# Loading low-rank factors in three parts, a 128-row update for batch 1, and a last tile finished in two column halves

### What is the reference?

```python
# x: (32, 512, 512) fp32; u = v = factors: (32, 1, 512, 16); cond: (32, 512); W: (512, 512); fc_bias: (512,)
z1 = einsum('bfi,bir->bfr', x, v[:, 0]) / 512
z  = einsum('bfr,bor->bfo', z1, u[:, 0]) / 16
y  = einsum('bfi,oi->bfo', x, W) + fc_bias + z + cond[:, None, :]
out = x + gelu(y, approximate=False)
```

### Which lines change?

The factors of groups 1 to 7 were one transfer of 896 KB between the stacks of batches 1 and 2. Now only group 1's (128 KB) are loaded there; those of groups 2 to 7 follow the stack of batch 3, ahead of the load of x for batch 3. Batch 1's update multiplies all 128 rows of the stack instead of 64; VectorE clears the upper 64 rows at the start. Of the last batch, the last tile (`y3`) is finished in two halves of 256 columns: two GELUs, two additions, and two stores, the first issued by SyncE and the second by ScalarE.

```diff
+    LAST_PARTS = [(slice(CHUNKS - 1, CHUNKS), slice(n * EDGE, (n + 1) * EDGE)) for n in range(2)]
-        f_loaded = [sem("f_loaded_group0"), sem("f_loaded_rest")]
+        f_loaded = [sem("f_loaded_group0"), sem("f_loaded_group1"), sem("f_loaded_rest")]
+        stack_zeroed = sem("stack_zeroed")
...
+        def store(engine, t, j, part):
+            chunks, cols = part
+            engine.dma_start(batch_chunks(out_t, UNROLL * t + j, chunks)[:, :, cols],
+                             result[j % SLOTS][:, chunks, cols]).then_inc(stored[j % SLOTS], 16)
...  (SyncE)
             stack_factors(0, 1)
-            sp.dma_start(f_parts[:, 1:GROUPS, 2, :], factors[:, 1:GROUPS, :]).then_inc(f_loaded[1], 16)
+            sp.dma_start(f_parts[:, 1, 2, :], factors[:, 1, :]).then_inc(f_loaded[1], 16)
             stack_factors(0, 2)
             load_x(sp, 0, 2)
...
                 if is_first(t, j):
+                    sp.dma_start(f_parts[:, 2:GROUPS, 2, :], factors[:, 2:GROUPS, :]).then_inc(f_loaded[2], 16)
                     load_x(sp, 0, 3)
...
                 if is_last(t, j):
-                    parts[1:] = [slice(m, m + 1) for m in range(HALF, CHUNKS)]
+                    parts[1:] = [(slice(m, m + 1), whole_row) for m in range(HALF, CHUNKS - 1)] + [LAST_PARTS[0]]
...  (ScalarE)
+                columns = [slice(0, ROWS)]
+                if is_last(t, j) and m == CHUNKS - 1:
+                    columns = [cols for _, cols in LAST_PARTS]
+                for cols in columns:
+                    nc.scalar.activation(result[j % SLOTS][:, m, cols], y[m][:, cols], ACT.Gelu,
+                                         bias=bias[:, bass.ds(b * CHUNKS + m, 1)]).then_inc(gelu_ready, 1)
...
             groups(act, step)
+            act.wait_ge(result_ready, 2 * BATCHES + 2)
+            store(act, GROUPS - 1, UNROLL - 1, LAST_PARTS[1])
...  (VectorE)
             nc.vector.memset(f_first[TILE:P - RANK, :], 0.0).then_inc(f_first_zeroed, 1)
+            nc.vector.memset(f_stack[1][TILE:P, :, :].bitcast(fp32), 0.0).then_inc(stack_zeroed, 1)
...
             groups(dve, step)
-            for m in range(HALF, CHUNKS):
+            for m in range(HALF, CHUNKS - 1):
                 add_x(GROUPS - 1, UNROLL - 1, slice(m, m + 1))
+            for chunks, cols in LAST_PARTS:
+                add_x(GROUPS - 1, UNROLL - 1, chunks, cols)
...  (TensorE, rank_update)
+                if in_whole(t, j):
+                    pe.wait_ge(stack_zeroed, 1)
...
-                    rows = half_rows(0 if in_whole(t, j) else c % TILES)
+                    rows = slice(0, P) if in_whole(t, j) else half_rows(c % TILES)
```

More of the change, by code:

```diff
@@ L219, in step @@
                 if is_first(t, j):
+                    sp.dma_start(f_parts[:, 2:GROUPS, 2, :], factors[:, 2:GROUPS, :]).then_inc(f_loaded[2], 16)
                     load_x(sp, 0, 3)
-                parts = [slice(0, HALF), slice(HALF, CHUNKS)]
+                whole_row = slice(0, ROWS)
+                parts = [(slice(0, HALF), whole_row), (slice(HALF, CHUNKS), whole_row)]
                 if is_last(t, j):
-                    parts[1:] = [slice(m, m + 1) for m in range(HALF, CHUNKS)]
+                    parts[1:] = [(slice(m, m + 1), whole_row) for m in range(HALF, CHUNKS - 1)] + [LAST_PARTS[0]]
                 for n, part in enumerate(parts):
                     sp.wait_ge(result_ready, 2 * b + n + 1)
-                    sp.dma_start(batch_chunks(out_t, b, part),
-                                 result[j % SLOTS][:, part, :]).then_inc(stored[j % SLOTS], 16)
+                    store(sp, t, j, part)
                 if j == 0 and not last_group:
@@ L238, in _ @@
             sp.wait_ge(stored[0], 2 * 16 * BATCHES // SLOTS)
-            sp.wait_ge(stored[1], 2 * 16 * BATCHES // SLOTS + 16 * (HALF - 1))
+            sp.wait_ge(stored[1], 2 * 16 * BATCHES // SLOTS + 16 * HALF)
         @block.scalar
@@ L243, in split_factors @@
             def split_factors(t):
-                act.wait_ge(f_loaded[0 if isinstance(t, int) and t == 0 else 1], 16)
+                act.wait_ge(f_loaded[t if isinstance(t, int) and t < 2 else 2], 16)
                 nc.scalar.activation(f_parts[:, bass.ds(t, 1), 0, :].bitcast(fp32r),
@@ L292, in gelu @@
                     act.wait_ge(bias_ready, 1)
-                nc.scalar.activation(result[j % SLOTS][:, m, :], y[m][:, :], ACT.Gelu,
-                                     bias=bias[:, bass.ds(b * CHUNKS + m, 1)]).then_inc(gelu_ready, 1)
+                columns = [slice(0, ROWS)]
[4 more added lines that the diff above has]
+                                         bias=bias[:, bass.ds(b * CHUNKS + m, 1)]).then_inc(gelu_ready, 1)
             act.wait_ge(idle_zeroed, 1)
@@ L379, in _, with add_x @@
                                     .to_broadcast([P, BATCHES, CHUNKS]), ALU.add).then_inc(bias_ready, 1)
[L381 to L385, removed]
+            def add_x(t, j, chunks, cols=slice(0, ROWS)):
+                dve.wait_ge(gelu_ready, CHUNKS * (UNROLL * t + j) + chunks.stop + cols.start // EDGE)
+                part = result[j % SLOTS][:, chunks, cols]
+                nc.vector.tensor_tensor(part, part, x_in[j][:, chunks, cols], ALU.add).then_inc(result_ready, 1)
             def finish_previous(t, j):
```

### What does the profiler show before the change?

One profiled execution on the slowest core, in us unless ns is written; L12 is line 12 of the kernel. 1 busy time (PEld: TensorE's weight loads), 2 busy tenths in 40 slices (PEclk: granted clock), 3 DMA queues, 4 the chain that ended last, 5 costly groups with the idle time before them and its releaser, 6 DMA issues.

```text
span 378.3 us, 7900 instructions
## 1 busy us (share of the span) xinstructions
PE 371.0 (98%) x3111; PEld 302.0 (80%) x3111; DVE 296.7 (78%) x182; ACT 203.8 (54%) x209; POOL 0.7 (0%) x5
## 2 busy tenths in 40 slices
PE   8989999999999999999999999999999999999995
PEld 4768888888888888888888888888888888888874
DVE  5699788887788877788877878878778987778932
ACT  5385445665455565545565446575445665446531
POOL 0000000000000000000000000000000000000000
PEclk9999999999999999999999999999999999999999
DMA  7999887678786778787678886777887777883222
GB/s 242 258 248 334 280 269 230 204 234 246 217 267 223 204 233 243 220 264 231 194 231 246 233 251 229 204 233 236 241 244 233 202 235 231 244 243 124 113 113 112
DMA packets 27565, 85.50 MB, mean 226 GB/s; under 512 B 6752, under 2 KB 6880, under 8 KB 23584
## 3 DMA queue, kind: packets, MB, share of 16 engines
q1 hardware_dynamic: 27552, 85.32, 73.5%
HBM read 35.75 MB, written 33.55 MB: 183 GB/s over the span
## 4 chain that ended last, share of the span: by engine, by line
PE 93%; SPq 3%; DMA 2%; DVE 1%; issue 0%; ACT 0%; DVEq 0%
PE y L454 86%; PE update L538 4%; SPq L186 2%; DMA f_stack<-f_parts 1%; PE y L438 1%; PE y L446 1%; PE y L442 1%; DMA base_w<-w_t 1%; DVE full_w L335 0%; SPq L206 0%; ACT result L293 0%; DVE result L385 0%; DVE f_parts L331 0%; DVE w_low L331 0%; DVE x_low L331 0%
## 5 line engine op out<-in xcount | busy, mean ns | idle before, releaser
L454 PE MATMUL y<-x_high,w_high 64*128 64x512 f32 x960 | 186.9, 386 | 0.0
L454 PE MATMUL y<-x_low,w_high 64*128 64x512 f32 x960 | 186.9, 386 | 0.0
L293 ACT ACTIVATE result<-y,bias 128x512 f32<-128x512 f32 x128 | 81.2, 686 | 159.1 <-PE y L454 151.3
L454 PE MATMUL y<-x_high,w_low 64*128 64x512 f32 x960 | 128.3, 386 | 0.0
L385 DVE TENSOR_TENSOR result<-result,x_in 128x1024 f32<-128x1024 f32 (+1 forms) x65 | 78.3, 1204 | 55.7 <-ACT result L293 55.7
L454 PEld LDWEIGHTS y<-x_low,w_high 64*128 64x128 f32 x960 | 89.9, 184 | 18.9
L454 PEld LDWEIGHTS y<-x_high,w_high 64*128 64x128 f32 x960 | 89.9, 184 | 18.9
L454 PEld LDWEIGHTS y<-x_high,w_low 64*128 64x128 f32 x960 | 89.9, 184 | 18.9
L335 DVE SCALAR_TENSOR_TENSOR full_w<-update,base_w 128x2048 f32<-128x2048 f32 (+2 forms) x36 | 73.9, 2054 | 21.6 <-PE update L538 18.6
L331 DVE TENSOR_TENSOR w_low<-full_w,w_high 128x2048 fp32r<-128x2048 f32 (+1 forms) x35 | 73.5, 2101 | 0.3
L331 DVE TENSOR_TENSOR x_low<-x_in,x_high 128x2048 fp32r<-128x2048 f32 (+1 forms) x35 | 73.5, 2100 | 0.0
(11 more groups left out here) (18 smaller groups left out, 22.9 us busy)
## 6 DMA issues: line engine op xcount, KB each, us to landing
out_t<-result SPq DMA_DIRECT2D x63, 512.0 KB, 3.4
x_in<-x_t SPq DMA_DIRECT2D x31, 1024.0 KB, 6.2
f_stack<-f_parts SPq DMA_DIRECT2D x183, 64.0 KB, 4.2
f_stack<-f_parts SPq DMA_DIRECT2D x122, 32.0 KB, 4.4
x_in<-x_first SPq DMA_DIRECT2D x4, 256.0 KB, 4.1
base_w<-w_t SPq DMA_DIRECT2D x4, 256.0 KB, 4.3
f_parts<-factors SPq DMA_DIRECT2D x1, 896.0 KB, 8.8
out_t<-result SPq DMA_DIRECT2D x2, 256.0 KB, 2.5
```

What stands on the lines that cost most here:

```text
L293: nc.scalar.activation(result[j % SLOTS][:, m, :], y[m][:, :], ACT.Gelu, bias=bias[:, bass.ds(b * CHUNKS + m, 1)]).then_inc(gelu_ready, 1)
L454: return nc.tensor.matmul(y[m][:, :], w[rows, c, m * P:(m + 1) * P], x[rows, c, :], start=first, stop=last)
```

### What were the times without the change?

| | |
|---|---|
| time, median of 3 runs (lowest to highest) | 381.37 us (380.54 to 382.89) |
| the profiled execution: its time, its span | 380.12 us, 378.3 us |
| TensorE (PE) busy | 371.0 us, 98% of the span |
| VectorE (DVE) busy | 296.7 us, 78% |
| ScalarE (ACT) busy | 203.8 us, 54% |
| DMA queue q1 (16 engines) | 73.5% |
| chain that ended last, by engine | PE 93%, SPq 3%, DMA 2%, DVE 1% |
| DMA from factors of groups 1 to 7 | 896.0 KB, 8.8 us to landing |

### What did the forecast say?

The prediction took TensorE, busy for 98% of the span, to bound the kernel. About 0.65 us at the start and 0.35 us in the tail made 1.0 us of 381.37, so 380.4 us, range 379.0 to 381.5.

### Faster or slower?

Run time stayed within half a per cent, down by 0.4%.

| | before | after |
|---|---|---|
| time, median of 17 runs (lowest to highest) | 381.98 us (380.47 to 383.63) | 380.21 us (379.64 to 380.91) |
| ratio, 95% interval | | 0.996 (0.9946 to 0.9974) |
| profiled execution: time, span | 380.12 us, 378.3 us | 380.21 us, 378.3 us |

The change takes 0.4% off, about 1.5 us (1.0 to 2.1), and the spread shrinks from 3.2 to 1.3 us. So the two traces show what changed, but not how much it is worth.

What follows compares the result with a forecast made beforehand.

Steps and rivals of the forecast that it cites:

- Step 1: Whole kernel: the change can act only ahead of batch 2's update at 22.53 us and in the tail behind the last product.
- Step 2: Start: batch 2's stack lands 1.5 to 2.5 us sooner, not all gained, as batch 1's products need batch 0's first two GELUs.
- Step 3: Start: gains about 0.65 us, 0.47 from the wait for batch 2's stack plus 0.2 from the 128-row update.
- Step 4: Batch 1's update on 128 rows: update, weights and GELUs come about 0.2 us sooner; the clearing falls into VectorE's idle time.
- Step 5: Tail: halves overlap GELU and addition, about 0.3 us, smaller last store perhaps 0.1; second queue may cost that back; 0.35 us.
- Step 6: Near 26 us: moved 768 KB delay batch 3's x, stalling ScalarE's split and TensorE, about 382.5 us; given little chance.

### Why was the prediction right, and which term was too small?

**The cause.** The kernel became faster because 768 KB of factors no longer stand ahead of batch 2's stack in SyncE's queue. With that part of the change alone the kernel measured a ratio of 0.9964 (0.9945 to 0.9983), the whole change 0.996 (0.9946 to 0.9974); another 768 KB put in that place made the kernel before slower by 0.85% (0.52 to 1.17). The chain of waits tells the same: before, TensorE's gapless run began at 22.53 us, at the landing of that stack; with the factors alone moved, batch 2's update begins at 20.77 us without waiting for it.

**The number: in part luck.** 380.4 us was forecast and 380.21 measured. The forecast set out from the median of three runs, 381.37, where 17 runs gave 381.98, and took 1.0 us off, where the medians differ by 1.77. An origin 0.6 us too low and a gain 0.8 us too small nearly cancel.

**Step 1, where the change can act: right.** The prediction said that only the stretch up to batch 2's update and the tail count. In eight profiled executions the span behind the start of batch 3's update is 344.1 to 344.2 us, or 343.7 with the halved tail, whatever was done at the start.

**Step 2, the stack lands 1.5 to 2.5 us sooner and the GELUs take over: right in kind.** Before, the stack's last transfer landed at 22.49 us; with the factors moved, alone or with the whole change, it was issued at 17.5 us and took 2.4 or 2.3 us, so it landed near 19.9, 2.6 us sooner. TensorE then waits for batch 0's first two GELUs, 1.04 and 1.27 us. The landing's lead was not all gained, as forecast.

**Step 3, the size of 0.65 us at the start (0.47 for the wait, 0.2 for the 128-row update): too small.** The 0.47 was read rightly, but from one execution of before, of 380.12 us, which lies below all 17 timed runs (median 381.98). There the first weight load of batch 1's products, which had waited for the stack, came only 0.47 us after the second GELU (22.87 against 22.40); and the profiled execution with the factors alone moved, in which the GELUs begin at nearly the same time (21.15 and 21.20 us), starts batch 3's update 34.17 - 33.72 = 0.45 us sooner. The typical run loses more: the factors' part alone measured about 1.4 us (0.6 to 2.1). The traces show two ways. In the kernel with only the tail changed, whose start is that of before, the stack held batch 2's update 1.3 us beyond the second GELU (25.75 against 24.45 us; in the execution that was read, 22.53 against 22.40). In the one with only the 128-row update TensorE's granted clock fell to 0.50 (1.2 GHz) behind the wait, which cost batch 1's products 1.6 us (12.50 against 10.90).

The clocks of the timed runs give an estimate of the split. By a mean granted clock of 0.996 or lower the clock fell in 12 of 30 runs of the kernel before, in one of 12 with the factors alone moved and in one of 17 with the whole change. Between the runs without a fall, moving the factors saves 381.3 - 380.5 = 0.8 us; so of about 1.4 us some 0.8 are the stack's earlier landing alone, and some 0.6 come with falls of the clock that no longer happen. The two may not be apart, since a run with a longer wait may also be one in which the clock falls. Seven matmuls that filled 1.7 us of the wait in the kernel before gave a ratio of 0.999 (0.9967 to 1.0013), which neither shows nor excludes the clock's share.

Beside the clock's row: the Trainium skill's page "TensorE: Matmul & The Clock Gate", section "HAM oscillation — how this bites in real kernels", says that a TensorE left waiting for DMAs drops to its slow clock and starts the next products on it. The trace agrees that a wait for DMAs can end in the slow clock: it fell to 0.50 behind 1.87 us of waiting, which is shorter than the gaps that the page warns of. It differs in that the first products behind the wait still ran at 1.00; and behind 2.81 us, in the kernel with only the tail changed, the clock did not fall. What decides it no run here shows.

**Step 4, 0.2 us from the 128-row update: failed.** It forecast that the update and all behind it would come 0.2 us sooner, because four 128-row matmuls take 1.07 us elsewhere and the four 64-row ones took 1.20. With this part alone the kernel measured a ratio of 1.0013 (0.9992 to 1.0035), an interval too wide to tell 0.2 us; the traces tell. In its place the 128-row update took 1.17 and 1.16 us, not 1.07, and from its start to the weights' start it saves 0.03 us (1.20 against 1.23); from its start to the first GELU it is 5.34 and 5.35 us, against 5.37 to 5.40 with 64 rows. The gap of 0.35 us where TensorE goes from 128 rows to 64 could be saved ahead of the update only if batch 1's stack had landed by then; with the 128-row update TensorE idles another 0.56 and 1.56 us there. That the clearing costs nothing was right: VectorE does it at 2.20 us and then idles for 1.65.

Beside the gap's row: the Trainium skill's page "TensorEngine Tiling (Array Packing)", section "Key Properties", says that changing the tiling mode drains the array. The trace agrees, with 0.35 us idle ahead of the 64-row update that follows 128-row products.

**Step 5, the tail, 0.35 us: right.** From the last GELU's start to the end of the span it is 3.9 us in both executions with the last tile finished in halves and 4.3 to 4.4 in those without; with this part alone the kernel measured a ratio of 0.9988 (0.9958 to 1.0017), too little to be told from nothing by the times. The second queue, ScalarE's, cost nothing visible: its 128 KB landed in 2.1 us, the first half's in 2.0.

**Step 6, the rival that the 768 KB in their new place would hold up batch 3's x: did not come, as held.** In the trace of the whole change the chain is TensorE without a gap from 23.36 us on, although that x was issued behind the factors, at 26.05 us instead of 25.47.

### What carries over to other kernels?

A DMA whose data is wanted late costs something if it stands ahead of one that is wanted now; order the queue by when each load is needed, and price the move by the next thing that TensorE waits for, not by the landing's lead. Before sizing a start-up wait from one trace, set the profiled execution's own time beside the spread of the timed runs: a wait that ends by DMA landings varies, and the typical run can lose several times what the luckiest one shows (here about 1.4 us against 0.47). A busy share says little about speed: with the change TensorE's weight loads went from 80% to 95% of the span (302.0 to 360.3 us) at the same mean of 184 ns each and the same 10.88 us for a batch's 96 products.

### What did the runs show that was not expected?

- The granted clock can fall about one microsecond after TensorE has resumed. In the kernel with only the 128-row update it waited until 22.84 us, and the clock was 1.00 up to 23 us, 0.85 in the next microsecond and 0.50 from 24 to 27. Behind the longer wait with the extra load it fell the same way, for the same 1.6 us; with that wait filled by matmuls of an idle tile it stayed at 1.00 in the profiled execution, the fastest of 12, but by the mean clock it fell in 5 of the 12 timed runs (7 of 7 unfilled).
- Batch 1's stack, which the change does not touch, lands at very different times: its update began at 15.77 to 17.88 us in eight executions, without an order by where the factors stand (15.77 and 16.63 with them moved). In all eight batch 0's GELUs begin 5.34 to 5.40 us after that update, so with batch 2's stack out of the way this is now what sets the start.
